# Latents' first products inside the norm in front of them, and experts' first-layer products between the projections

### Which function is being tuned?

```python
x = _layernorm(x + _L0_attn_ref(x, ...))
x = _layernorm(x + _L0_xattn_ref(ctx_1024, x, mask, ...))
x = _layernorm(x + _L0_ffn_ref(x, router_w, w1, w2))
...
def _L0_xattn_ref(x, latents, mask, ...):              # x: context, latents: 32 x 56 x 128
    ln = layernorm(latents, ln_l_g, ln_l_b)
    q = ln @ W_q
    kv = concatenate([layernorm(x, ln_x_g, ln_x_b) @ W_kv, ln @ W_kv], axis=1)
    qn, kn = rmsnorm(q, q_gamma) * SCALE, rmsnorm(k, k_gamma)      # over each head of 64, 2 heads
    ...                                                # masked softmax(qn kn) v, @ W_out + b_out
def _L0_ffn_ref(x, router_w, w1, w2):
    ...                                                # top 2 of 8 sigmoids, scaled to 1: cw
    a = square(relu(einsum('td,edw->etw', xf, W1e)))
    return einsum('etd,te->td', einsum('etw,ewd->etd', a, W2e), cw)
```

### Which lines change?

`stage_norm` gets hooks. In the norm in front of the latents, the first eight products are issued behind the transposes of chunks 1 to 3, into free parts of the norm's own banks of PSUM; VectorE evicts q and k behind its last tile, ScalarE v behind its last copy, and GpSimd squares the first chunk. The folded weights, the mask and the constants go to GpSimd and the one-hot fill to ScalarE's start in that norm. The latents' stage makes the other eight products, in another order on each engine. In the experts' stage six units are issued before the first tile and two more before each tile from the third on; roots, residuals, transposes and the scaled rows of one chunk stand between the tiles of the next.

```diff
@@ stage_norm
-        follow = router is not None or narrow
+        follow = router is not None or narrow or (beside is not None and "products" in beside)
...
+                    if beside and "products" in beside:          # TensorE, end of each c
+                        beside["products"](pe, c, y, xt, kept)
...
+                if beside and "takes" in beside:                 # VectorE, end
+                    beside["takes"](ve, y, xt)
...
+                    if beside and "copies" in beside:            # ScalarE, end of each c
+                        beside["copies"](act, c, y, xt)
@@ stage_latents, beside the norm
+        FIRST = 2 * TPC
-        def zeros(pool):
-            pool.memset(lT[:, :, L:LP], 0.0)
-            pool.memset(negmask[:, :, :], 0.0)
+        def folds(pool):
+            pool.memset(lT[:, :, L:LP], 0.0).then_inc(filled, 1)
+            pool.memset(negmask[:, :, :], 0.0)
...
+            pool.wait_ge(loads, ALL)
+            pool.tensor_scalar(gw[:, :, :], w[:, 1:3, :], lng[:, 0:1], None, ALU.mult)
...
+            pool.tensor_scalar(negmask[0:B, :, :], mask8[:, :].rearrange("b (p k) -> b k p", k=KT), -NEG, NEG, ALU.mult, ALU.add)
+            pool.wait_ge(first_qk, TPC)
+            square(pool, 0, first_sq)
+        def place(m, y, xt):
+            return (y[:, 0, :], y[:, 1, :], xt[:, 0, :], y[:, 2, :], xt[:, 1, :], y[:, 3, :], xt[:, 2, :])[m % 7]
+        def first_products(pe, c, y, xt, kept):
+            if c == 3:
+                pe.wait_ge(filled, 1)
+                pe.wait_ge(loads, ALL)
+            for m in {3: (0, 1, 2), 4: (3, 4), 5: (5, 6), 6: (7,)}.get(c, ()):
+                pe.wait_ge(kept.sem, kept(min(c, 5) - 2))
+                if m == 7:
+                    pe.wait_ge(first_qk, 1)
+                    pe.wait_ge(first_v, 1)
+                product(pe, m, place(m, y, xt), first_qkv)
+        def first_lines(act):
+            act.activation(onehot[:, :, :], over(core.ident[:, 0:B].unsqueeze(2), [P, B, QR]), ACT.Copy)
+        def first_values(act, c, y, xt):
...
+            for m in range(FIRST if c == NC + 1 else 0):
+                act.wait_ge(first_qk, m + 1)
+                act.activation(vl[:, m, :, 0:DH], place(m, y, xt)[:, 2 * D:3 * D]..., ACT.Copy).then_inc(first_v, 1)
+        def first_queries(ve, y, xt):
+            for m in range(FIRST):
+                ve.wait_ge(first_qkv, m + 1)
+                ve.tensor_copy(qk[:, m, :, :], place(m, y, xt)[:, 0:2 * D]...).then_inc(first_qk, 1)
@@ stage_latents, TensorE
-                    products(0)
-                    pe.wait_ge(s["fold"], 3)
+                    products(2)
...
-                    products(1)
-                    products(2)
+                    turn(0)
+                    products(3)
...
-                    for c in range(NC + 1):
+                    for c in range(1, NC + 1):
...
-                        if c == 0:
-                            products(NC - 1)
@@ stage_latents, ScalarE (take: now of one tile, not of a chunk)
                     take(0)
                     take(1)
-                    act.wait_ge(s["masked"], 1)
-                    act.activation(onehot[:, :, :], ...)
                     root(0)
                     take(2)
+                    take(3)
+                    root(1)
+                    take(4)
+                    take(5)
+                    keep(0)
+                    take(6)
+                    take(7)
                     act.wait_ge(s["mkt"], 1)
                     act.activation(mkT[:, :], ps[:, 0, 0:D], ACT.Copy).then_inc(s["mktc"], 1)
-                    root(1)
-                    keep(0)
-                    take(3)
...
-                    act.activation(negmask[0:B, :, :], ...)
@@ stage_latents, VectorE
-                    for c in range(NC + 2):                      # unit(c), total(c + 2), keep(c - 1), evict(c - 2)
...
+                    unit(0)
+                    folded()
+                    unit(1)
+                    keep(0)
+                    total(2)
+                    keep(1)
+                    unit(2)
+                    total(3)
+                    evict(0)
+                    unit(3)
+                    keep(2)
+                    evict(1)
+                    keep(3)
+                    evict(2)
+                    evict(3)
@@ stage_weighed, TensorE
-                for c in range(NC + LEAD):
-                    if c < NC:
-                        products(pe, c)
...
-                opened(pe)
-                for c in range(NC):
+                def next_units(n):
+                    if n == 0:
+                        return range(FIRST, FIRST + AHEAD)       # FIRST, AHEAD = E, 6
+                    return range(FIRST + AHEAD + 2 * (n - 2), min(FIRST + AHEAD + 2 * (n - 1), NC * E)) if n >= 2 else ()
...
+                for n in range(NT):
+                    for u in next_units(n):
+                        product(pe, u)
+                    for half in range(HALVES):
+                        if n >= 2:
+                            pe.wait_ge(s["weighed"], place(n - 2, half, EH - 1) + 1)
+                        project(pe, n // TPC, n, half, pj[0:T2, (n * HALVES + half) % 4, :]).then_inc(s["projected"], 1)
+                    if n == 11:
+                        opened(pe)
+                        turn(0)
+                    if n == 13:
+                        turn(1)
+                turn(2)
+                turn(3)
@@ stage_weighed, ScalarE
+                evict(act, range(FIRST, 3 * E))
                 act.wait_ge(s["next_eps"], 1)
+                roots(0)
+                evict(act, range(3 * E, 4 * E - 2))
+                residual(0)
+                roots(1)
+                evict(act, range(4 * E - 2, 4 * E))
+                residual(1)
...
@@ stage_weighed, VectorE, inside weigh_chunk
+                        if c and n == c * TPC + 1:
+                            scale_and_offset(c - 1)
+                            next_rows(c - 1)
```

More of the change, by code:

```diff
@@ L406, in _ @@
                         act.wait_ge(turned.sem, turned(c - 1))
-                        if follow:
[L408 to L414, removed]
+                        if gain is None:
+                            last = act.activation(to, view(xt[:, c - 2, 0:CH]), ACT.Copy)
+                        elif shift is None:
+                            last = act.activation(to, view(xt[:, c - 2, 0:CH]), ACT.Copy, scale=gain)
+                        else:
+                            last = act.activation(to, view(xt[:, c - 2, 0:CH]), ACT.Identity, bias=shift, scale=gain)
+                        if follow:
+                            last.then_inc(kept.sem, 1)
+                    if beside and "copies" in beside:
+                        beside["copies"](act, c, y, xt)
                     if beside and "scalar" in beside:
@@ L901, in stage_latents @@
         mask8 = sb("mask8", [B, S2], U8)
+        gw = sb("gw", [D, 2, D])
+        bias = sb("bias", [D, D])
+        negmean = sb("negmean", [D, D])
+        qk = sb("qk", [P, NT, 4, DH])
+        sq = sb("sq", [P, 2, TPC, 4, DH])
+        floor = sb("floor", [P, 1])
         loads = core.sem("bq_loads")
+        first_qkv, first_qk, first_v, first_sq, filled = (core.sem(f"bq_{n}") for n in "qkv qk v sq filled".split())
+        FIRST = 2 * TPC
         def load(sp):
@@ L915, in load, with square @@
                 sp.dma_start(xc[:, n, :, :], context_in(core)[n]).then_inc(ctx_loads[n], 16)
-        def zeros(pool):
-            pool.memset(lT[:, :, L:LP], 0.0)
-            pool.memset(negmask[:, :, :], 0.0)
-        ALL = 10 * 16
+        ALL = 10 * 16
+        def square(pool, c, done):
+            tiles = qk[:, c * TPC:(c + 1) * TPC, :, :]
+            pool.tensor_tensor(sq[:, c % 2, :, :, :], tiles, tiles, ALU.mult).then_inc(done, 1)
+        def folds(pool):
+            pool.memset(lT[:, :, L:LP], 0.0).then_inc(filled, 1)
+            pool.memset(negmask[:, :, :], 0.0)
+            pool.memset(negmean[:, :], -HINV)
+            pool.memset(floor[:, :], 1e-8)
+            pool.memset(mv_ext[:, :, DH:VW], HINV)
+            pool.memset(vl[:, :, :, DH:VW], 1.0).then_inc(filled, 1)
+            pool.wait_ge(loads, ALL)
+            pool.tensor_scalar(gw[:, :, :], w[:, 1:3, :], lng[:, 0:1], None, ALU.mult)
+            pool.tensor_scalar(bias[:, :], core.ones[:, :], lng[:, 1:2], HINV, ALU.mult, ALU.mult)
+            pool.tensor_scalar(gam[:, 0:1], gam[:, 0:1], gam[:, 1:2], float(DH) ** -0.5, ALU.mult, ALU.mult)
+            pool.wait_ge(filled, 2)
+            pool.tensor_scalar(negmask[0:B, :, :], mask8[:, :].rearrange("b (p k) -> b k p", k=KT), -NEG, NEG, ALU.mult, ALU.add)
+            pool.wait_ge(first_qk, TPC)
+            square(pool, 0, first_sq)
@@ new lines, in place, with product @@
+        def place(m, y, xt):
+            return (y[:, 0, :], y[:, 1, :], xt[:, 0, :], y[:, 2, :], xt[:, 1, :], y[:, 3, :], xt[:, 2, :])[m % 7]
+        def product(pe, m, out, done):
```

(157 more changed lines are left out.)

### Where does the old version spend its time?

How to read it: one execution, slowest core, us unless ns; L and a number is a source line. 1 busy time by engine, 2 the same in 40 slices (tenths; PEclk the granted TensorE clock), 3 DMA queues, 4 the chain that set the end, 5 groups by cost and what they waited for, 6 DMA issues and landing times. The chain is left out here.

```text
span 1188.6 us, 22008 instructions
## 1 busy us (share of the span) xinstructions
PE 997.4 (84%) x8207; PEld 743.7 (63%) x8207; DVE 965.4 (81%) x1835; ACT 693.8 (58%) x1474; POOL 605.2 (51%) x824
## 2 busy tenths in 40 slices
PE   8889998477599999999999899683587787878796
PEld 5556655154599999999999766531233333546655
DVE  5999999945598988988987456967899999777575
ACT  4676765045466666666666355267566566367553
POOL 4600000002788888888886423010899999425370
PEclk8698988788799999999999999987698898989989
DMA  3000000020311121121110000000200000000001
GB/s 77 1 2 1 1 1 1 1 82 36 123 45 70 64 77 70 64 77 71 63 52 1 1 22 5 1 1 0 68 1 0 1 0 1 1 1 3 2 1 31
DMA packets 18762, 33.34 MB, mean 28 GB/s; under 512 B 5200, under 2 KB 13888, under 8 KB 18656
## 3 DMA queue, kind: packets, MB, share of 16 engines
q1 hardware_dynamic: 18144, 31.89, 8.1%
q10 hardware_dynamic: 512, 0.05, 0.0%
HBM read 31.02 MB, written 0.92 MB: 27 GB/s over the span
## 5 line engine op out<-in xcount | busy, mean ns | idle before, releaser
L2343 POOL TENSOR_TENSOR m_h_in<-m_dtu,xT 128x896 f32<-128x896 f32 x64 | 132.1, 2087 | 57.1 <-ACT xT L2364 57.0
L819 DVE SCALAR_TENSOR_TENSOR l0r_u<-l0r_u,l0r_a_col 128x1024 f32<-128x1024 f32 x110 | 136.2, 1280 | 4.9 <-ACT l0r_u L726 4.9
L1206 POOL TENSOR_TENSOR bl_sc<-bl_sc,bl_topall 125x1456 f32<-125x1456 f32 x32 | 105.3, 3291 | 58.3 <-ACT bl_topall L1369 58.2
L2420 DVE TENSOR_TENSOR_SCAN m_hs<-msp_da,m_h_in 128x896 f32<-128x896 f32 x64 | 129.1, 2019 | 6.3 <-ACT msp_da L2382 5.9
L726 ACT ACTIVATE l0r_u<-l0r_pu 128x512 f32<-128x512 f32 x218 | 109.7, 634 | 31.0 <-PE l0r_pu L626 31.0
L626 PE MATMUL l0r_pu<-l0r_xs,l0r_eb 32*128 32x256 f32 x896 | 110.0, 476 | 6.0 <-ACT l0r_u L726 3.8
L1444 PE MATMUL bl_pS<-b_qw,bl_xcT 128*125 128x112 f32 x768 | 104.0, 278 | 0.0
L626 PEld LDWEIGHTS l0r_pu<-l0r_xs,l0r_eb 32*128 32x128 f32 x896 | 76.7, 217 | 38.4 <-ACT l0r_u L726 26.9
L918 POOL MEMSET bq_lT<- 128x256 f32 x1 | 0.3, 312 | 195.7 <-POOLq L544 195.7
L2302 PE MATMUL msp_py<-m_hc,ident 128*128 128x448 f32 x192 | 93.8, 619 | 3.2 <-DVE mg_gT L2411 3.2
L1376 ACT ACTIVATE bl_sq<-bl_pX 125x512 f32<-125x512 f32 x96 | 57.2, 597 | 62.8 <-PE bl_pX L1433 34.5
(11 more groups left out here) (406 smaller groups left out, 2403.2 us busy)
## 6 DMA issues: line engine op xcount, KB each, us to landing
b_xc<-in_ctx SPq DMA_DIRECT2D x16, 750.0 KB
bl_more<-in_ctx SPq DMA_DIRECT2D x16, 750.0 KB
x_tm<-in_x SPq DMA_DIRECT2D x1, 896.0 KB, 8.4
cw_cT<-in_ctx_headT SPq DMA_DIRECT2D x1, 896.0 KB, 4.4
out_dram<-x_tm SPq DMA_DIRECT2D x4, 224.0 KB, 2.5
l0r_xr<-in_x SPq DMA_DIRECT2D x4, 192.0 KB, 5.0
w_up<-in_L_ffn_w SPq DMA_DIRECT2D x1, 512.0 KB, 4.1
w_down<-in_L_ffn_w SPq DMA_DIRECT2D x1, 512.0 KB, 5.3
```

The source lines that it names most:

```text
L819: ve.scalar_tensor_tensor(state(c, i, r), prev, a_col[:, :], state(c, i, r), ALU.mult, ALU.add).then_inc(s["step"], 1)
L1206: pool.tensor_tensor(sc[0:KP, n % 3, :, :], sc[0:KP, n % 3, :, :], over(topall[0:KP, n % 2, :].unsqueeze(1), [KP, KT + 1, QR]), ALU.subtra ...
L2343: pool.tensor_tensor(h_in[:, n % NI, :, :], dtu[:, k % 2, :, :], both_halves(bs[:, n % NB, :]), ALU.mult).then_inc(s["db"], 1)
L2420: ve.tensor_tensor_scan(hs[:, n % NS, :, :].rearrange("p h q -> p (h q)"), da[:, n % 2, 0:H2 * CH], h_in[:, n % NI, :, :].rearrange("p h q ...
```

### How long did it take before?

| | |
|---|---|
| median of 3 runs | 1185.48 us (1185.44 to 1190.45) |
| the profiled execution | 1190.34 us |
| its span in the trace | 1188.60 us |
| granted TensorE clock, mean | 0.912 of full speed |
| TensorE busy | 997.4 us (84%) |
| VectorE busy | 965.4 us (81%) |
| ScalarE busy | 693.8 us (58%) |
| GpSimd busy | 605.2 us (51%) |

### What happened to the run time?

Faster: a run takes 1.1% less time than it did.

With the change the kernel takes 1174.56 us (median) against 1188.01 us for the kernel before; the ratio is 0.9885, with a 95% interval of 0.9859 to 0.9912. In a second comparison it was 0.9881 (0.9851 to 0.9912), 1175.05 us against 1186.89 us. So the kernel is faster by 1.2%, some 12 to 14 us; 20 us were forecast.

What follows compares the result with a forecast made beforehand. Barriers close every stage, so the latents' chain and VectorE's weighing of the experts set the end. About 10 us net from the latents plus 10.7 less 0.7 from the experts gave 20 us: 1165.5 us, 1159 to 1174 eight times in ten.

Steps and rivals of the forecast that it cites:

- the 10 us for the latents: Latents' stage: 16.2 us of products, evictions, fill and waiting go, about 2.5 and 3.7 us are given back, net about 10 us.
- those for the experts: Experts' stage: VectorE's idle 4.78 us before the first tile and 5.92 us before the fifth go, 10.7 us less about 0.7.
- what still stands in front of the first normalisation: Latents' stage: two of the remaining evictions and both sums still precede the first normalisation, about 3.7 us given back.
- a longer norm: Norm before the latents: products queue ahead of its last transposes, values are evicted behind its last copy, about 2.5 us given back.
- the failed step: Experts' stage: with two units per tile in between, TensorE should finish inside VectorE's 2.2 us for a tile.
- danger case: Experts' stage at TensorE's lower clock: products and projections about 3.5 us a tile, 1.3 us over VectorE's pace, 21 us for sixteen.
- The second mis-sized term: Experts' stage: roots come late behind the evictions and a table load, about 0.7 us lost.
- the rival: Broken-up stream leaves TensorE at its lower clock; time about 1186 us. No own chance; within 0.5% 0.05, slower 0.02.
- strongest other case: Experts' stage: TensorE stays at its lower clock, 21 us for sixteen tiles, ending at about 1186 us; no chance of its own.

### Why was the prediction right in direction and too high in size?

**The main cause of the outcome.** The time, 1174.56 us, lies just above the range given, 1159 to 1174 us. The kernel is 1.2% faster because of the latents; the experts' part gives nothing that can be measured. With the latents' part alone the kernel had a ratio of 0.9903 to the one before (interval 0.9877 to 0.9930), with the experts' part alone 0.9993 (0.9970 to 1.0016). Of the 20 us forecast, the 10 us for the latents came, and those for the experts did not: their stage, from VectorE's first constant in it to the first of the next stage, went from 70.96 to 69.75 us, and VectorE's waits in it, for projections and for the square roots of the layer norm, from 10.9 to 9.8 us.

**The latents: right.** The forecast took 16.2 us away (the first products and evictions, the one-hot fill, a wait of 4.62 us for the second turn), gave 3.7 us back for what still stands in front of the first normalisation, and 2.5 us for a longer norm: net 10 us. (The first of these pieces reads 8.5 us in its row, where the forecast has 8.4.) In the trace the stage fell from 37.6 to 24.6 us, 13.0 us where 12.5 were forecast, and the norm in front, from VectorE's first fill to the last copy, grew from 19.4 us (243.55 to 262.97) to 21.8 us (237.93 to 259.75):

```profile
243.55 0.06 DVE L365 MEMSET l0p_next_eps<- 112x1 f32 x1 [0.36 <-PEq L544]
...
261.58 1.39 ACT L414 ACTIVATE bq_lT<-l0p_xt,bq_lng 128x448 f32<-128x448 f32 x2
```

```profile
237.93 0.06 DVE L367 MEMSET l0p_next_eps<- 112x1 f32 x1 [0.35 <-PEq L550]
...
259.47 0.28 ACT L979 ACTIVATE b_vl<-l0p_y 128x128 f32<-128x128 f32 x1 [0.37 <-DVE bq_qk L985]
```

From the norm's start to the context stage's it is 10.6 us less (57.6 to 47.1 us); in the kernel with this part alone it was 8.4 us less. All seven traces (the kernel before, the change, each part alone, and the change with one or both of the two edits told below) bear that out: 57.6 and 57.8 us with the old code of the latents, 47.1 us three times and 49.2 and 49.3 us with the new. The two longer ones had a lower clock in the stage: eight records of the later products took 4.38 and 4.44 us there instead of 2.75.

**The experts: the failed step.** A unit is one expert's first-layer product, a tile 112 rows with eight projections that VectorE weighs. The prediction said that "with two units per tile in between, TensorE should finish inside 2.2 us", VectorE's time for a tile. TensorE takes 3.25 us: 1.50 us for two units and 1.75 us for a tile's eight projections. The numbers stood in the trace before:

```profile
728.90 6.18 PE L1721 MATMUL f_ph<-xT,w_up 128*128 128x448 f32 x16
...
745.83 4.07 PE L1789 MATMUL f0r_pj<-w_down,f_hidden 128*112 128x128 f32 x32 [0.19 <-DVE f0r_z L1656]
```

The profile shows each of these products as two matmul records, so the first row is eight units, 0.77 us each, and the second the projections of two tiles, 2.0 us a tile: with two units about 3.5 us. The prediction gave no sum for its 2.2 us. Its own danger case, "about 3.5 us a tile" at the lower clock, is about what the stage needs at the higher one.

The Trainium skill, page "FP8 and Floating Point Precision", section "TensorE Precision Notes", says that true FP32 makes four passes through the array. An estimate worked out from that, if a pass takes one column in each cycle of the higher clock, 2.4 GHz: two units of 448 columns 2 x 448 x 4 / 2.4 GHz = 1.49 us, eight experts of 128 columns 8 x 128 x 4 / 2.4 GHz = 1.71 us. The times in the trace agree, 1.50 and 1.75 us; the four passes themselves don't show in it, which has two records for a product.

**The second mis-sized term.** For square roots of the layer norm that come late behind ScalarE's evictions and a table load, 0.7 us were forecast. They cost more, 3.5 us in VectorE's own waits for them, 2.95 us of it before the first: ScalarE's order puts the first roots behind the eviction of the 24th unit, and this unit is issued late because TensorE is at 3.25 us a tile. The moments that they are taken from were there at 713.09 us, the last operation of the eviction ended at 716.25, the table load took 1.28 us, and VectorE got the roots at 718.08, after 2.95 us of standing still:

```profile
712.71 0.38 DVE L1756 BATCH_NORM_AGGREGATE f0r_mv<-f0r_raw 112x2 f32<-112x6 f32 x4
```

```profile
715.68 0.57 ACT L1809 ACTIVATE f_hidden<-f_hidden 128x448 f32<-128x448 f32 x1
716.27 1.28 ACT L1688 ACT_TABLE_LOAD   x1
717.56 0.30 ACT L1688 ACTIVATE f0r_std<-f0r_mv,eps_ln 112x4 f32<-112x4 f32 x1
```

Meanwhile it didn't free the projections' banks, TensorE stopped for 2.92 us and came back at a lower clock for some 4 us (0.59 on average from 722.2 to 726.4; eight matmul records in 2.00 us instead of 1.13), and VectorE then waited 3.21 us for it.

So the lead was won and spent: the weighing started 9.6 us after the stage's start instead of 15.1 us, and ended 62.5 us after it instead of 62.3. Taking the roots up two tiles later, nothing else, brought the stage to 64.80 us, 4.95 us less; halving the columns of the units in between, with the root order as it was, brought it to 63.76 us. Either removes more than half of the 8.8 us by which the stage missed its forecast of 61.0 us, so that part of the loss needs both: a hold on VectorE, and a TensorE without reserve to make it good. With the columns halved the clock didn't fall behind the hold either, and whether the halving kept it up is open. The other 3 to 4 us came back with neither edit, nor with both together (64.60 us, with a lower clock for part of that stage); with the roots taken up later, VectorE still waits 4.9 us for projections. Two waits stand ahead of the hold, 1.53 and 1.09 us. They are the pace: with the columns halved they were 0.79 and 0.35 us, each 0.74 us less, which is what a tile's units took less.

**What the rival did.** The prediction's strongest other case, a lower clock through the whole experts' stage and 1186 us, didn't come: the clock in the stage was 0.93 on average before and after. While tiles were weighed it fell for some 4 us only, behind the 2.92 us stop.

### What carries over to other kernels?

Work moved between the steps of a consumer is hidden only if the producer's whole step, old and new work together, is shorter than the consumer's: add up the busy rows of one step on both engines, and count how many tiles a row that merges several instructions holds. When a short operation in the consumer's stream needs a result that stands late in a third engine's queue, take it up a tile or two later: here this alone cut the experts' stage from 69.75 to 64.80 us in the trace, though the whole kernel's ratio (0.9868, interval 0.9837 to 0.9898) isn't apart from that of the change as it was (0.9881). And in a chain of several engines, such as the latents', removing what the order of the streams made wait paid as forecast, 10.6 and 8.4 us for 10: each removed piece could be read beforehand as a row or a gap on one engine.

### What did the runs show of the hardware that was not expected?

In the latents' stage the first normalisation of q and k on VectorE took 2.93 us in the changed kernel, the other three 1.22 to 1.23 us. GpSimd's squares of the third chunk had begun 0.04 us earlier and ran to 265.44:

```profile
263.59 2.93 DVE L1145 TENSOR_TENSOR bq_qk<-bq_qk,bw_inv 128x1024 f32<-128x1024 f32 x1
```

```profile
263.55 1.89 POOL L935 TENSOR_TENSOR bq_sq<-bq_qk 128x1024 f32<-128x1024 f32 x1 [1.61 <-ACT b_vl L1087]
```

VectorE's excess of 1.70 us is about GpSimd's remaining 1.85 us, as if it had waited rather than run slower. A second row says so more plainly: an operation that took 0.16 us in the other chunks took 1.43 us and ended at 272.93, right behind a square on GpSimd that ran from 271.01 to 272.90:

```profile
271.50 1.43 DVE L1140 TENSOR_TENSOR bw_inv<-bw_inv,bq_floor 128x16 f32<-128x16 f32 x1
```

The new order brought these together; before, the two operations took 1.22 to 1.23 us and 0.17 to 0.18 us. The Trainium skill, page "SBUF — State Buffer", section "Who interferes with whom", says that a VectorE instruction with two SBUF inputs contends with a GpSimd instruction that reads SBUF, and calls the ports that the two share an exclusive lock; this trace agrees, with 2.93 and 1.43 us. In the experts' stage of the changed kernel four scaled rows on VectorE took 1.11 us alone and 1.73 us, twice, beside a GpSimd square.

The granted clock fell behind some stops of TensorE and not behind others, and the length of the stop alone doesn't tell which. In the latents' stage the new code has the same stop of 2.83 us in five executions: behind it eight records of the products took 2.75 us in three of them (granted clock 1.00) and 4.38 and 4.44 us in the other two (0.68 on average over the 5.3 us behind the stop, so at the lower level, 1.2 GHz, for part of that time). In the experts' stage TensorE came out of a stop of 2.92 us with eight records in 2.00 and 2.05 us instead of 1.13, in both executions that have it; out of one of 2.25 us, with the columns halved, with eight records in 1.13 us; and in the kernel before out of two stops of 2.70 us at a granted clock of 1.00.
